# Middle block of a four-layer kernel: where the preparation of the second sampling stands among the rows

## The chip, the cores and the metric

The kernel runs on one core of one Trainium2 chip. The metric is the device time of one execution in microseconds (us); lower is better. TensorE is PE in the profile (its weight loads are PEld), VectorE is DVE, ScalarE is ACT, GpSimd is POOL, and SP issues plain DMAs.

## The reference

Two images of 128 channels and 48 by 48 points go through four residual layers, each on a group norm of its input. Layer 0 and layer 2 are deformable samplings: offsets are computed from the input, four corners are gathered for each of 9 taps and each point, weighted and summed. Layer 1 is an involution with a 7 by 7 window whose weights come from the input. Layer 3 is attention over the 2304 points with 8 heads.

```
x = x + L0(gn(x))   # 1x1 conv, offsets, bilinear gather of 9 taps, depthwise sum
x = x + L1(gn(x))   # h = relu(batchnorm(w1 x)); wgt = w2 h  (128 x 49 maps)
                    # out += wgt[:, :, i, j] * xpad[:, :, i:i+H, j:j+W]   for 49 taps
x = x + L2(gn(x))   # om = conv3x3(x): 18 offsets, 9 masks; g = bilinear gather at tap + offset
                    # out = sum over taps of w_dc[tap] @ (g * sigmoid(mask))
x = x + L3(gn(x))   # softmax(q k / 4) v, then wo
```

## The kernel before

The program is three blocks, one after the other, with a barrier between them (line 626 ends the middle one): `sampling_layer` (layer 0), `middle_layer` (layer 1, layer 2 of image 0, and the preparation of layer 2 of image 1) and `attention_layer` (layer 3; it also gathers and sums layer 2 of image 1, from the table, indices and weights that the middle block has prepared). Each engine's program in the middle block is one loop over `step`, and the order of work on an engine is the order of the code in that loop; engines wait for one another by semaphores.

**Rows.** Steps 0 to 83 are the 84 rows of layer 1 (12 chunks of 384 points, 7 rows ky of the window each; chunks 0 to 5 are image 0). In a row PE makes 7 taps of weights (`weights`, L1035, in threes, called trios here), DVE multiplies each with the shifted input (`multiply`, L830), one engine adds three of the seven products to three others (`sum_row`: POOL at L634, or DVE at L839 for rows from `INDEX_AT - 1` = 55 on), and PE adds the four left into one bank by transposes (`add`, L1050), three rows later. After a chunk's seventh row its sum is turned back (`turn_back`, L1060) and added to x (`into_x`, L845, at the step with (step - 3) % 7 == 0), and `statistics` (L850) takes its moments one step later.

**Preparation of layer 2 for image b**, counted in steps from `NORM2_AT` = (46, 85): statistics of the image (`gather_stats`, `means`, `variance`, `root`), normalised image (`normalised`, L883), five groups of token transposes (`turn_tok`, L1079, copied by ACT in `take_tok`, L714, and written to a table in DRAM by SP, L676), the 3x3 convolution for offsets and masks in two rounds (`offsets`, L1089, copied in `take_offsets`, L719), their transposes (`turn_offsets`, L1102), `add_base` (L890), `take_mask` (L724), `indices` (L899 to L915, the gather's index at L913), `weights_of` (L921 to L928). For image 0 these use one PSUM bank, `SIDE`, so each group of tokens waits until the one before it has been copied. Inside a step, `side(step, 0)` stands on PE between the trios and `side(step, 1)` behind the row's transposes; ACT's loop has the same two places.

**Sampling of image 0**: 18 tiles of 128 points; tile t has the steps `GATHER_AT` + 2t and + 2t + 1 (`GATHER_AT` = 61). POOL gathers 9 taps in three groups (`fetch`, L646) from three steps before `GATHER_AT`; ACT scales corners (L743), DVE mixes them (`mix`, L942), PE turns each group into the SIDE bank (`turn_samples`, L1122), ACT takes it (`take_turned`, L755), PE multiplies with w_dc (`combine`, L1133) and DVE adds (`add_sample`, L950; `sample_stats`, L957). A tile's slot of corners is free for the tile two further on once PE has turned it. From tile `LATE` on, DVE does more of the mixing, and ACT and PE less. The loop has `STEPS` = 98 steps, so 14 steps (84 to 97) follow the last row; they finish the tiles and prepare image 1.

The constants that place all this, as they stand before:

```
NORM2_AT = (NCH * K7 + LAG + 1, B * NCH * K7 + 1)
INDEX_AT = NORM2_AT[0] + 10
GATHER_AT = INDEX_AT + 5
STEPS = GATHER_AT + 2 * TILES + 1
LATE = (B * NCH * K7 - GATHER_AT) // 2 + 2
```

## Time and profile before

| | |
|---|---|
| median of 3 runs | 2139.8 us (2138.97 to 2140.18) |
| profiled execution, its own time | 2140.26 us |
| its span, first to last instruction | 2138.5 us |
| busy, share of the span | PE 79%, DVE 82%, ACT 55%, POOL 50% |
| granted TensorE clock, mean | 0.874 (1.0 is 2.4 GHz, 0.5 is 1.2 GHz) |

The profile is of one execution. Its page has the busy share of each engine, the span in 40 slices, and the costliest groups of instructions by line; the trace behind it answers for any stretch, line or engine. Times in it are counted from the span's first instruction. A busy share over the whole span mixes stages with different limits, so the stretches of the middle block are read one by one.

### The profile page before, as it was taken

The page shows a single profiled execution, that of the slowest core. Times are in us where ns is not written, and L with a number is a line of the kernel's source. Part 1 is how long each engine was busy: PE and PEld are TensorE (multiplying, and loading weights), DVE is VectorE, ACT ScalarE, POOL GpSimd, SP SyncE. Part 2 cuts the span into 40 slices and gives each one's busy share as a digit, 9 for nine tenths or more (in the row PEclk, how much of TensorE's full clock was granted, in tenths as well). Part 3 has the DMA queues.
Part 4 walks back from the last instruction along what each step waited for, and adds up shares of the span by engine and source line. Part 5 has one row for each costly group of instructions (what it writes and reads, how often), then busy time and mean ns, then how long its engine had stood idle before and what let it go on. Part 6 is the DMA issues. An engine that isn't in the chain of part 4 may idle for free.

```text
span 2138.5 us, 35520 instructions
## 1 busy us (share of the span) xinstructions
PE 1690.1 (79%) x11841; PEld 898.8 (42%) x11841; DVE 1749.9 (82%) x4137; ACT 1183.1 (55%) x3185; POOL 1074.6 (50%) x1232
## 2 busy tenths in 40 slices
PE   4222123249988899966899999999999999999998
PEld 2111112125554476654455555555444444444433
DVE  5888889878999799955888888888888888888871
ACT  3222222210000177764488888888677777777777
POOL 3777777726666377773777777775030000000000
PEclk8555555559999899998799999999999999999999
DMA  8777677720001166672534334432011011111101
GB/s 274 210 210 211 209 207 210 210 59 1 1 1 37 51 186 177 179 245 64 143 104 112 112 95 112 111 103 60 15 25 30 12 23 29 23 23 25 19 2 45
DMA packets 90856, 212.15 MB, mean 99 GB/s; under 512 B 18513, under 2 KB 43825, under 8 KB 90545
## 3 DMA queue, kind: packets, MB, share of 16 engines
q0 software_dynamic: 51840, 169.91, 26.9%
q1 hardware_dynamic: 38832, 39.97, 8.3%
q8 instruction: 94, 1.54, 0.3%
q14 instruction: 90, 0.73, 0.1%
HBM read 175.21 MB, written 13.37 MB: 88 GB/s over the span
## 4 chain that ended last, share of the span: by engine, by line
PE 45%; ACT 4%; DVE 2%; issue 2%; POOL 1%; DMA 0%; SPq 0%; ACTq 0%; POOLq 0%
PE ps L1859 14%; PE ps L1821 14%; PE ps L1837 11%; ACT l_e L1567 2%; PE ps L1917 2%; DVE l_mx L1691 1%; PE ps L1907 1%; PE ps L1844 1%; ACT corner L1538 1%; PE ps L1871 1%; PE ps L1877 0%; POOL corner L1425 0%; PE ps L1898 0%; POOL l_part L1434 0%; PE ps L1884 0%
## 5 line engine op out<-in xcount | busy, mean ns | idle before, releaser
L1691 DVE TENSOR_REDUCE l_mx<-ps 128x1 f32<-128x384 f32 x1728 | 835.8, 548 | 125.3 <-PE ps L1837 125.0
L1567 ACT ACTIVATE l_e<-ps 128x384 f32<-128x384 f32 x1728 | 726.8, 512 | 213.1 <-PE ps L1821 210.7
L1837 PE MATMUL ps<-l_ka,l_qs 96*128 96x384 bf16 x1728 | 573.3, 334 | 15.0 <-DMA l_qs<-l_part 8.8
L1821 PE MATMUL ps<-l_qs,l_ks 99*128 99x384 bf16 x1728 | 564.2, 331 | 4.8 <-ACT l_part L1594 1.6
L830 DVE SCALAR_TENSOR_TENSOR m_prod<-ps,c_b,pad 128x384 f32<-128x384 f32 x588 | 323.6, 607 | 39.8 <-PE ps L1035 38.6
L1859 PE MATMUL ps<-l_e,l_v_s 128*32 128x384 f32 x3456 | 333.4, 492 | 2.0 <-ACT l_e L1567 1.0
L549 PE MATMUL ps<-c_ident,l_samp 128*128 128x128 f32 x324 | 77.6, 424 | 312.4 <-DVE x_map L417 294.7
L1821 PEld LDWEIGHTS ps<-l_qs,l_ks 99*128 99x128 bf16 x1728 | 165.8, 97 | 360.5 <-ACT l_e L1567 190.3
L1464 POOL CAST l_nsp<-l_nm 128x3 bf16<-128x3 f32 x96 | 18.3, 191 | 522.2 <-DVE l_nm L1696 491.2
L259 POOL DMA_INDIRECT corner<-table,idx x216 | 204.8, 948 | 92.8 <-issue 64.6
L1035 PE MATMUL ps<-red,c_w 32*128 32x384 f32 x1176 | 193.1, 570 | 40.0 <-DVE m_prod L830 35.4
L398 DVE SCALAR_TENSOR_TENSOR ps<-corner,wts,ps 128x128 f32<-128x128 f32 x648 | 187.5, 351 | 37.0 <-ACT ps L335 31.8
L646 POOL DMA_INDIRECT corner<-table,idx x162 | 174.5, 1077 | 75.0 <-issue 46.6
L1837 PEld LDWEIGHTS ps<-l_ka,l_qs 96*128 96x128 bf16 x1728 | 169.8, 98 | 96.6 <-DVE l_mx L1691 38.7
L634 POOL TENSOR_TENSOR m_prod<-m_prod 128x1152 f32<-128x1152 f32 x55 | 144.7, 2631 | 118.2 <-DVE m_prod L830 118.1
L1425 POOL DMA_INDIRECT corner<-table,idx x162 | 156.3, 965 | 95.0 <-PE ps L1837 31.5
L549 PEld LDWEIGHTS ps<-c_ident,l_samp 128*128 128x128 f32 x324 | 64.2, 224 | 327.4 <-DVE l_samp L409 309.6
L335 ACT ACTIVATE ps<-corner,wts 128x128 f32<-128x128 f32 x216 | 68.4, 358 | 196.0 <-DMA corner<-table,idx 196.0
L1859 PEld LDWEIGHTS ps<-l_e,l_v_s 128*32 128x32 f32 x3456 | 111.7, 109 | 101.2 <-issue 68.2
L743 ACT ACTIVATE corner<-corner,wts 128x128 f32<-128x128 f32 x441 | 136.8, 392 | 23.5 <-DMA corner<-table,idx 23.3
L1050 PE MATMUL ps<-c_ident,m_prod 128*128 128x128 f32 x1008 | 147.5, 293 | 1.3 <-DVE m_prod L839 0.9
L1050 PEld LDWEIGHTS ps<-c_ident,m_prod 128*128 128x128 f32 x1008 | 119.3, 150 | 62.5 <-issue 56.5
(212 smaller groups left out, 1886.1 us busy)
## 6 DMA issues: line engine op xcount, KB each, us to landing
corner<-table,idx POOLq DMA_INDIRECT x540, 3.7
l_ka<-l_part SPq DMA_DIRECT2D x96, 72.0 KB
l_ks<-l_part SPq DMA_DIRECT2D x96, 72.0 KB
table<-l_tok SPq DMA_DIRECT2D x8, 640.0 KB, 7.3
table<-red SPq DMA_DIRECT2D x8, 640.0 KB, 6.2
l_qs<-l_part SPq DMA_DIRECT2D x90, 48.0 KB
l_qs<-l_part SPq DMA_DIRECT2D x96, 24.0 KB
out<-x_map SPq DMA_DIRECT2D x12, 192.0 KB, 1.9
```

The costliest lines, as they stand in the source:

```text
L259: nc.gpsimd.indirect_dma_start(corners[slot][:, k, :], None, from_row[b], bass.IndirectOffsetOnAxis(ap=idx[:, i * K2 + k:i * K2 + k + 1], ...
L398: last = nc.vector.scalar_tensor_tensor(into, corners[slot][:, k, j * 128:(j + 1) * 128], wts[:, w:w + 1], into, ALU.mult, ALU.add)
L646: nc.gpsimd.indirect_dma_start(corner[:, i % 2, k, :], None, from_row[0], bass.IndirectOffsetOnAxis(ap=idx[:, i * K2 + k:i * K2 + k + 1], ...
L830: nc.vector.scalar_tensor_tensor(prod[:, slot, j, :].rearrange("p (r w) -> p r w", w=W), ps[:, tap % W_RING, 0:CH].rearrange("p (r w) -> p ...
L1035: last = nc.tensor.matmul(ps[:, tap % W_RING, 0:CH], g["w2"][RED * j:RED * (j + 1), ky, half, :], red_of(c)[RED * j:RED * (j + 1), :], sta ...
L1050: last = nc.tensor.matmul(ps[:, ACC, i * 128:(i + 1) * 128], prod[:, row % RING7, j, i * 128:(i + 1) * 128], g["ident"][:, :], start=(ky = ...
L1425: nc.gpsimd.indirect_dma_start(corner[:, j % 2, k, :], None, g["table2"], bass.IndirectOffsetOnAxis(ap=g["idx2"][:, at:at + 1], axis=0),). ...
L1567: nc.scalar.activation(e[:, w % 2, i, :], ps[:, st_bank(at), 0:QC], ACT.Exp).then_inc(s["st_free"], 1)
L1691: nc.vector.tensor_reduce(mx[:, ga % MAX_SLOTS, u // NQC, u % NQC:u % NQC + 1], ps[:, ab_bank(at), 0:CH], AX.X, ALU.max) \
L1821: nc.tensor.matmul(ps[:, bank, 0:QC], ks[:, head % 2, kt * 128:(kt + 1) * 128], qs[:, gb % 3, j * QC:(j + 1) * QC], start=True, stop=True) \
L1837: nc.tensor.matmul(ps[:, bank, 0:CH], qs[0:KROWS, ga // CT % 3, q0:q0 + 128], ka[:, head % 2, k0:k0 + CH], start=True, stop=True).then_inc ...
L1859: last = nc.tensor.matmul(ps[32 * i:32 * i + 32, AV, 0:QC], v_s[:, (gb * CT + i) // NQC % 2, 2 * at + h, :], e[:, w % 2, h * CT + i, :], s ...
```

## The change

All of it is in `middle_layer`. The steps at which parts stand are now written in three tables, in half steps u = 2 (step - NORM2_AT[b]) + slot.

- `GATHER_AT` goes from 61 to 56 (the first gather from step 58 to 53), `STEPS` from 98 to 93, `LATE` from 13 to 16. DVE sums rows from 52 on (before, from 55).
- `statistics` stands in the same step as `into_x`. `gather_stats` and `variance` share the first step, `root` and `means` come in that step, `normalised` in the next.
- For image 0, the first round of the offsets stands ahead of the tokens and the second behind them; two groups of tokens share a half step.
- For image 0, `indices` stands in the step of the second `add_base`, two parts at a product, and `weights_of` in the next step.
- For image 1, the offsets come first, from half step 3, and the tokens behind them (half steps 7 to 11). `turn_offsets` moves from half steps 17 and 18 to 7 and 8, `indices` from step 94 to step 89.

```diff
-INDEX_AT = NORM2_AT[0] + 10
-GATHER_AT = INDEX_AT + 5
+GATHER_AT = NORM2_AT[0] + 10
+VECTOR_AT = GATHER_AT - 4
+OFFSETS_AT = ((3, 4, 5, 8, 9, 10), (3, 4, 5, 6))
+TURN_OFFSETS_AT = ((11, 12), (7, 8))
+TOKENS_AT = ((6, 6, 7, 7, 8), (7, 8, 9, 10, 11))
...
-            return row >= INDEX_AT - 1
+            return row >= VECTOR_AT
...
                     if j == 6 and q > 0 and q % K7 == 0 and q < ALL_ROWS - LAG:
                         into_x(q // K7 - 1)
-                    if j == 6 and q > 1 and q % K7 == 1 and q < ALL_ROWS - LAG:
                         statistics(q // K7 - 1)
...
-                        if at == 1:
+                        if at == 0 and j < 3:
                             gather_stats(b, j)
-                        if at == 2:
-                            variance(b, j)
-                        if at == 3 and j in (1, 3):
+                        if at == 0 and j > 3:
+                            variance(b, j - 4)
+                        if at == 1 and j in (1, 3):
                             normalised(b, j // 2)
-                        if at == 9 - b and j == 6:
+                        if at == TURN_OFFSETS_AT[b][0] // 2 and j == 6:
                             add_base(b, 0)
-                        if at == 10 - b and j == 2 - b:
+                        if at == TURN_OFFSETS_AT[b][1] // 2 and j == 2 - b:
                             add_base(b, 1)
-                        if b and at == 9:
-                            if j == 2:
-                                for part in range(K7):
-                                    indices(b, part)
+                        if at == TURN_OFFSETS_AT[b][1] // 2 and j == 2 and b:
+                            for part in range(K7):
+                                indices(b, part)
+                        if at == TURN_OFFSETS_AT[b][1] // 2 and b:
                             weights_of(b, j - 3)
-                        if not b and at == 11:
-                            indices(b, j)
-                        if not b and at == 12:
+                        if at == TURN_OFFSETS_AT[b][1] // 2 and j > 2 and not b:
+                            indices(b, 2 * (j - 3))
+                            indices(b, 2 * (j - 3) + 1)
+                        if at == TURN_OFFSETS_AT[b][1] // 2 + 1 and not b:
                             weights_of(b, j)
...
                 def turn_tok(b, q):
-                    pe.wait_ge(s["norm2"], 2 * b + 2)
+                    if b == 0 and q == 0:
+                        pe.wait_ge(s["offs"], 1)
...
                 def offsets(b, rd, taps):
-                    if b == 0 and taps[0] == 0:
+                    if rd == 0 and taps[0] == 0:
+                        pe.wait_ge(s["norm2"], 2 * b + 2)
+                    if b == 0 and rd and taps[0] == 0:
                         pe.wait_ge(s["tok"], TOKS)
-                        pe.wait_ge(s["offs"], rd)
```

PE, preparation of image 0, before: the token transposes (`c_ident,pad`) stand one group to half a step between trios (`c_w`) and rows' transposes (`m_prod`), and all are ahead of the offsets, which begin three rows behind the last one shown.

```order
L1079 MATMUL ps<-c_ident,pad 128x128 x4
L1035 MATMUL ps<-red,c_w 128x384 x6
L1050 MATMUL ps<-c_ident,m_prod 128x128 x9
L1079 MATMUL ps<-c_ident,pad 128x128 x4
L1035 MATMUL ps<-red,c_w 128x384 x3
L1050 MATMUL ps<-c_ident,m_prod 128x128 x3
L1079 MATMUL ps<-c_ident,pad 128x128 x4
L1035 MATMUL ps<-red,c_w 128x384 x3
L1050 MATMUL ps<-c_ident,m_prod 128x128 x9
L1079 MATMUL ps<-c_ident,pad 128x128 x4
L1035 MATMUL ps<-red,c_w 128x384 x3
L1079 MATMUL ps<-c_ident,pad 128x128 x4
```

PE at the same place now: three parts of the offsets (`c_w_om`) stand there, without a step between them, and the tokens follow behind the last row shown.

```order
L1034 MATMUL ps<-red,c_w 128x384 x6
L1049 MATMUL ps<-c_ident,m_prod 128x128 x9
L1090 MATMUL ps<-pad,c_w_om 32x384 x9
L1034 MATMUL ps<-red,c_w 128x384 x3
L1049 MATMUL ps<-c_ident,m_prod 128x128 x3
L1090 MATMUL ps<-pad,c_w_om 32x384 x9
L1034 MATMUL ps<-red,c_w 128x384 x3
L1049 MATMUL ps<-c_ident,m_prod 128x128 x9
L1090 MATMUL ps<-pad,c_w_om 32x384 x9
L1034 MATMUL ps<-red,c_w 128x384 x3
L1049 MATMUL ps<-c_ident,m_prod 128x128 x3
L1079 MATMUL ps<-c_ident,pad 128x128 x8
```

What moved: the convolution's first half stands directly behind the normalised image and the tokens behind it, and three long pieces stand among the trios of two rows.

PE behind the last row, before: from the mean's matmul (`n_mv,c_gavg`) on, groups of a tile (`corner`), their combination (`m_turned`), tokens (`pad`) and the first offsets (`c_w_om`).

```order
L1068 MATMUL ps<-n_mv,c_gavg 128x2
L1122 MATMUL ps<-c_ident,corner 128x128 x18
L1133 MATMUL ps<-m_turned,c_w_dc 128x128 x9
L1079 MATMUL ps<-c_ident,pad 128x128 x4
L1122 MATMUL ps<-c_ident,corner 128x128 x6
L1079 MATMUL ps<-c_ident,pad 128x128 x4
L1122 MATMUL ps<-c_ident,corner 128x128 x6
L1079 MATMUL ps<-c_ident,pad 128x128 x4
L1122 MATMUL ps<-c_ident,corner 128x128 x6
L1133 MATMUL ps<-m_turned,c_w_dc 128x128 x9
L1079 MATMUL ps<-c_ident,pad 128x128 x8
L1122 MATMUL ps<-c_ident,corner 128x128 x6
```

PE at the same place now, from the same matmul on.

```order
L1067 MATMUL ps<-n_mv,c_gavg 128x2
L1123 MATMUL ps<-c_ident,corner 128x128 x9
L1090 MATMUL ps<-pad,c_w_om 32x384 x15
L1123 MATMUL ps<-c_ident,corner 128x128 x9
L1090 MATMUL ps<-pad,c_w_om 32x384 x12
L1123 MATMUL ps<-c_ident,corner 128x128 x9
L1134 MATMUL ps<-m_turned,c_w_dc 128x128 x9
L1090 MATMUL ps<-pad,c_w_om 32x384 x27
L1123 MATMUL ps<-c_ident,corner 128x128 x6
L1103 MATMUL ps<-c_ident,m_offc 128x3x32 x3
L1079 MATMUL ps<-c_ident,pad 128x128 x4
L1123 MATMUL ps<-c_ident,corner 128x128 x6
```

What moved: the offsets stand between the groups of tile 15 and are complete ahead of tile 16; their transposes (`m_offc`) and the tokens stand among the groups of tile 16. Before, the mean's matmul stood behind tile 12, now behind tile 14.

## Rows read from the trace of the kernel before

**Rows 1.** Stretches: us; busy us of PE, PEld, DVE, ACT, POOL; clock; DMA.

```profile
660.00:735.20 75.20, 65.94 (x476) 36.23 (x474) 58.87 (x110) 7.17 (x13) 26.01 (x10) 0.95 0.12 36
735.20:756.60 21.40, 17.13 (x81) 10.20 (x80) 19.18 (x38) 9.92 (x32) 16.63 (x15) 0.63 0.53 159
756.60:909.90 153.30, 143.90 (x1131) 106.87 (x1129) 149.82 (x318) 111.02 (x353) 116.01 (x106) 0.99 0.62 181
909.90:936.40 26.50, 15.65 (x116) 13.46 (x115) 15.76 (x53) 17.79 (x54) 19.86 (x20) 0.91 0.67 192
936.40:965.40 29.00, 23.00 (x171) 15.72 (x173) 12.09 (x45) 17.07 (x51) 21.99 (x24) 0.90 0.91 297
965.40:990.70 25.30, 18.71 (x132) 13.52 (x126) 13.20 (x45) 10.14 (x28) 0.01 (x1) 0.87 0.06 20
```

**Rows 2.** POOL's timeline: start, us, line, [idle before, what ended it].

```profile
735.71 0.97 POOL L646 DMA_INDIRECT corner<-table,idx  x1 [19.80 <-DVE idx L913]
...
906.13 1.54 POOL L646 DMA_INDIRECT corner<-table,idx  x1 [1.83 <-PE ps L1122]
...
964.47 0.95 POOL L646 DMA_INDIRECT corner<-table,idx  x1 [0.30 <-issue]
```

**Rows 3.** DVE's timeline around and behind the last row.

```profile
909.33 0.60 DVE L830 SCALAR_TENSOR_TENSOR m_prod<-ps,c_b,pad 128x384 f32<-128x384 f32 x1
...
921.35 0.55 DVE L850 BATCH_NORM_STATS2 n_bst<-x_map 128x6 f32<-128x384 f32 x1
...
935.60 0.87 DVE L883 TENSOR_SCALAR pad<-x_map,n_gm,n_rstd 128x1152 f32<-128x1152 f32 x1
...
990.41 0.29 DVE L957 BATCH_NORM_STATS2 n_bst<-x_map 128x6 f32<-128x128 f32 x1
```

**Rows 4.** PE's timeline, preparation of image 0.

```profile
687.13 0.60 PE L1079 MATMUL ps<-c_ident,pad 128*128 128x128 f32 x4
687.66 0.92 PE L1035 MATMUL ps<-red,c_w 32*128 32x384 f32 x6
688.51 1.20 PE L1050 MATMUL ps<-c_ident,m_prod 128*128 128x128 f32 x9
...
692.85 2.14 PE L1089 MATMUL ps<-pad,c_w_om 128*32 128x384 f32 x18
694.91 0.92 PE L1035 MATMUL ps<-red,c_w 32*128 32x384 f32 x6
...
716.89 0.81 PE L1102 MATMUL ps<-c_ident,m_offc 96*128 96x96 f32 x6
```

**Rows 5.** L830, steps 46 to 57: what ended DVE's idle time, us, times.

```profile
  PE ps L1035: 15.8, 11
```

**Rows 6.** DVE's adding of two rows, one tile apart.

```profile
764.82 1.35 DVE L839 TENSOR_TENSOR m_prod<-m_prod 128x1152 f32<-128x1152 f32 x1
...
777.52 1.34 DVE L839 TENSOR_TENSOR m_prod<-m_prod 128x1152 f32<-128x1152 f32 x1
```

**Rows 7.** Stretch: DVE busy, second add_base to indices of image 1.

```profile
974.85:978.65 3.80, 3.52 (x10) 0.67 0.00 0
```

**Rows 8.** Groups behind the last row: count, busy us, mean ns, idle before <-releaser.

```profile
L1122 PE MATMUL ps<-c_ident,corner 128*128 128x128 f32 x126 | 19.2, 296 | 16.5 <-ACT m_turned L755 15.5 <-DVE x_map L950 1.0
L1089 PE MATMUL ps<-pad,c_w_om 128*32 128x384 f32 x108 | 13.4, 523 | 0.0
L714 ACT COPY red<-ps 128x512 f32<-128x512 f32 x5 | 2.8, 583 | 3.5 <-PE ps L1079 3.5
```

**Rows 9.** SP's table writes: image 0 (four), then the last two of image 1.

```profile
DMA to landing us min/median/max: 3.4/4.9/6.8
...
DMA to landing us min/median/max: 9.2/10.8/12.3
```

**Rows 10.** PE's timeline, last group and combination of tile 17.

```profile
986.30 0.85 PE L1122 MATMUL ps<-c_ident,corner 128*128 128x128 f32 x6 [0.66 <-ACT m_turned L755]
987.71 2.28 PE L1133 MATMUL ps<-m_turned,c_w_dc 128*128 128x128 f32 x18 [0.57 <-ACT m_turned L755]
```

More of the change, by code:

```diff
@@ L758, in side @@
                     for b in range(B):
-                        at = step - NORM2_AT[b]
-                        if at == 2 and slot == 1:
+                        u = 2 * (step - NORM2_AT[b]) + slot
+                        if u == 1:
                             root(b)
-                        if at >= 4 and 2 * (at - 4) + slot < TOKS:
-                            take_tok(b, 2 * (at - 4) + slot)
-                        n = 2 * at + slot - 13
-                        if n == (2, 1)[b]:
-                            take_offsets(b, 0)
-                        if n == (5, 3)[b]:
-                            take_offsets(b, 1)
-                        if n == (6, 4)[b]:
-                            take_mask(b, 0)
-                        if n == (7, 5)[b]:
-                            take_mask(b, 1)
+                        for q in range(TOKS):
+                            if u == TOKENS_AT[b][q]:
+                                take_tok(b, q)
+                        for rd in range(ROUNDS):
+                            if u == OFFSETS_AT[b][(rd + 1) * len(OFFSETS_AT[b]) // ROUNDS - 1]:
+                                take_offsets(b, rd)
+                            if u == TURN_OFFSETS_AT[b][rd]:
+                                take_mask(b, rd)
                 relu(0)
@@ L982, in beside @@
                         into_x(CHS - 1)
-                    if j == 6 and step == ALL_ROWS + 1:
                         statistics(CHS - 1)
@@ L1138, in side @@
                     for b in range(B):
-                        at = step - NORM2_AT[b]
-                        if at == 1 and slot == 1:
+                        u = 2 * (step - NORM2_AT[b]) + slot
+                        if u == 1:
                             means(b)
-                        if at >= 4 and 2 * (at - 4) + slot < TOKS:
-                            turn_tok(b, 2 * (at - 4) + slot)
-                        n = 2 * at + slot - 13
-                        if b == 0 and 0 <= n < 6:
-                            offsets(b, n // 3, range(n % 3 * 3, n % 3 * 3 + 3))
-                        if b and 0 <= n < 4:
-                            offsets(b, n // 2, range(n % 2 * 5, min(K2, n % 2 * 5 + 5)))
-                        if n == (6, 4)[b]:
-                            turn_offsets(b, 0)
-                        if n == (7, 5)[b]:
-                            turn_offsets(b, 1)
+                        for rd in range(ROUNDS):
+                            if u == TURN_OFFSETS_AT[b][rd]:
+                                turn_offsets(b, rd)
+                        for q in range(TOKS):
+                            if u == TOKENS_AT[b][q]:
+                                turn_tok(b, q)
+                        parts = len(OFFSETS_AT[b]) // ROUNDS
+                        taps = -(-K2 // parts)
+                        for n, at in enumerate(OFFSETS_AT[b]):
+                            if u == at:
+                                offsets(b, n // parts, range(n % parts * taps, min(K2, (n % parts + 1) * taps)))
                 def sample(step, place):
```

## The prediction

> **What bounds the kernel now.** The page's chain of waits does not reach back past the barrier at the end of the middle block, so I read that block by stretches, starting from the table of windows [rows 1]. The block ends with DVE's last statistic at 990.7 us [rows 3]; the attention behind it is not edited, and I keep its 1147.8 us (2138.5 - 990.7) as they are. So the question is what end the block gets.
>
> It shows four regimes. From 660.0 to 735.2 (steps 46 to 57, image 0's preparation) PE is the busiest: 65.9 of 75.2 us [rows 1], and DVE's products lose 15.8 us waiting for PE's weights [rows 5]. The gather starts at 735.7, when the index is there [rows 2]. From 756.6 to 909.9 (rows 61 to 83) DVE is busy 149.8 of 153.3 us [rows 1], so there the row's length is DVE's work. Behind the last product (909.9, called E) come 80.8 us in which no engine is near full: PE has 15.7, 23.0 and 18.7 us of work in 26.5, 29.0 and 25.3 [rows 1]. The limit there is a chain through engines that work in order: PE's tile groups wait 15.5 us in all for ACT's copies [rows 8], the gather goes on to 965.4 [rows 2], and only then do the last two tiles follow the offsets.
>
> Price list, from start to start where rows follow one another [rows 4]: a token group 0.53, a trio of weights 0.85, an offsets part of three taps 2.06, a turn of offsets 0.8; a row's transposes 1.4 (nine last 1.20, three a third of that); ACT's token copy 0.58 [rows 8].
>
> **Part 1: rows 46 to 52 instead of 46 to 57.** Nothing is removed: five token groups, six offsets parts, two turns and the index arithmetic now lie on seven rows. PE has in them, from the burst of 24 transposes that opens row 46 (660.2): burst 2.8, mean 0.4, 14 trios 11.9, five rows' transposes 7.1, offsets 12.4, tokens 2.7, turns 1.5, together 38.8 us. To this come waits with nothing behind them on PE's queue to fill in: the offsets wait for the normalised image (DVE's second half is done about 1.7 us after PE gets there), two tokens and the second round wait for a copy (0.75 each, the copy and its signals: 2.3), and the second turn waits for `add_base` and the mask, behind a table load on ACT (2.0). Behind each of these waits stand the weights of the next products, so DVE waits too. PE is through at 660.2 + 44.8 = 705.0. DVE then has five products of row 52 (2.7), the second `add_base` with the indices (3.8, [rows 7]) and `into_x` with `statistics` (1.1). The gather starts at about 713, where before it was 735.7; row 53 starts where row 58 stood at 735.2. **-22.2 us.** Bounds: without the waits 707; with the waits doubled 719.
>
> Two edits here cost nothing. The first token group now waits for the first round's copy; a trio and three transposes (1.3 us) stand between, and the copy takes 0.58. If ACT were late, the weights behind the token would be late with it. The table of image 0 is written from about 689, when the last token is copied, and lands by 697 [rows 9]; the index arithmetic covers it until 713, where the gather waits for both.
>
> **Part 2: five more rows with the gather.** From its start to E there were 26 rows in 174.7 us; now there are 31. A pair of such rows (one tile) takes 12.70 us [rows 6], so five more cost **+31.8 us**. The price holds a row's sum on DVE (1.35, so the three sums that leave POOL are in it) and half a tile's mixing, which the steps behind E did before. POOL's spare time in these rows hides the gather (it waits for PE's free slot, 1.83 us at 906.13 [rows 2]); PE's tile groups are hidden by DVE. So E moves from 909.9 to about 919.5: the rows end later, not earlier. Parts 1 and 2 alone lose 9.6 us.
>
> **Part 3: statistics beside `into_x`.** 0.55 us [rows 3] moves ahead of the point where DVE waits for PE's burst, at up to eleven boundaries. Where there is such a wait it costs nothing, where not it moves nothing: 0 to -5. I take **-1**, since DVE hardly waits in rows 61 to 83 and the rows before are mostly DVE's too.
>
> **Part 4: nine steps behind the last row instead of 14.** Four tiles are left (14 to 17) instead of six and a half. Times from the new E:
> - Three rows' transposes, chunk 11 turned back, `into_x`, `statistics`: done at +8.2. Before it was +12.0 [rows 3], since ACT had a whole half tile of corners ahead of its copy.
> - Tile 14's third group and combination stand ahead of the mean (+13.0); variance +13.9, table load and root +15.0, two halves of normalising (0.87 each [rows 3], the corners' mixing between) +17.2. Before this was at 936.5, +26.6 [rows 3].
> - Then PE in its order: offsets 12.3 (13.4 with slow pieces [rows 8]), two groups and the combination of tile 15 4.4, tiles 16 and 17 9.0 (a group of six 0.75, a combination 2.2 [rows 10]), turns 1.5, tokens 2.7: 29.9 us. Waits for ACT's copies: 6.5, about half of the 15.5 of before, because tile 15's are hidden behind offsets. DVE's last add and statistic: +54.4.
> - The gather is no limit now: three tiles are left at E - 10, and tile 17's last group waits for the slot of tile 15, which PE frees behind the offsets (+25.6); it lands at about +33, and tile 17 is only turned from +47.
> - The tokens are last now: the fifth group is copied at +49.1, and SP's write lands 6.8 us behind its issue [rows 9], so +56.3. SP waits for it before the barrier. This is late next.
> - Some of it runs at 1.2 GHz, as before (0.91, 0.90, 0.87 [rows 1]: twice what is missing to 1.0, over the three stretches, is 17 us at the lower level). A like share of 56 us with PE three quarters busy costs some 3 us.
>
> The stretch goes from 80.8 to about 59.5: **-21.3 us**. Bounds: 53 without PE's waits, 67 with the low clock longer and the write slow.
>
> **Sum.** -22.2 + 31.8 - 1 - 21.3 = -12.7 us. From the profiled execution's own 2140.3 us (its span of 2138.5 and 1.8 around it; 0.5 over the median of the runs) that is **2127.5 us**, 0.6% less.
>
> **A rule about the last write.** In the trace the table's writes land after 3.4 to 6.8 us where no gather runs, and after 9.2 to 12.3 where one does [rows 9]; I took 6.8, because I place the gather's end 15 us before the write. The Trainium skill (DMA: Bandwidth & Descriptors, "Issuing engines are not separate DMA queues") says that DMAs of all engines run on the same 16 DMA engines and interleave, whoever starts them. By that rule a gather still going at the write would bring 12.3 and the sum to -7.2; the trace agrees with it, and it is the first rival.
>
> **Rivals.**
> 1. *The last write collides, or the low clock stays longer behind the rows.* 12.3 instead of 6.8 adds 5.5; the clock, at 0.63 as from 735.2 to 756.6 [rows 1] instead of 0.89, would add about 5. For it: the tail stays full of short waits. Against it: nothing is gathered for 15 us by my times. The time is 2133 to 2140. Chance 0.17.
> 2. *PE's waits close.* If the copies are always ready, rows 46 to 52 give 6 more and the tail ends at 53: 2127.5 - 6 - 6 = 2115.5 at the most, 2120 for half of it. For it: PE's queue has other work between most of them. Against it: one bank, SIDE, for image 0. Chance 0.16.
> 3. *Slower: PE at 1.2 GHz in rows 46 to 52.* The 38.8 us of PE work there would about double if all of it ran at the lower level. Losing 12.7 us takes a third of it at that level; a half costs 19.4 and gives 2147. For it: behind the preparation the clock fell to 0.63, with PE busy 80% [rows 1]. Against it: before, with PE busy 88%, it stood at 0.95, and now PE is 87% busy. Chance 0.05.
> 4. *The change does nothing net*: five rows with the gather cost more than counted, as tile 0's corners come late for row 54, where ACT and DVE must have them 11 us after the gather's start, as before. Then 31.8 becomes 40 and the time 2136 to 2142. Chance 0.04.
>
> **The numbers.** The forecast's own case (2122 to 2133) has 0.58. The range of 2118 to 2137 takes in most of rivals 1 and 2 and leaves out the ends. This kernel's runs tell changes of about 0.2% (4.3 us) from none. Faster by more: 0.58 + 0.16 + 0.11 of rival 1 = 0.85. Within: 0.09. Slower: 0.06.
>
> **What would show it.** Right: gather's start at 710 to 718; the last product at 915 to 923, later than before; offsets of image 1 complete about 35 us behind it; the last instruction of the block 57 to 62 us behind it; SP waiting a few us for the last write. Wrong: granted clock under 0.9 between 660 and 705; products in rows 56 to 83 waiting more than some 5 us for PE; the stretch behind the rows over 68 us.

## The result, and the profile after

| | before | after |
|---|---|---|
| median of five runs | 2139.8 us (2138.66 to 2140.44) | 2129.73 us (2128.89 to 2131.18) |
| ratio | | 0.9955, 95% interval 0.994 to 0.9969 |
| span of the profiled execution | 2138.5 us | 2129.4 us |
| granted clock, mean | 0.874 | 0.875 |

The change is 10.1 us faster; forecast were 12.3 (2127.5 against a median of 2139.8). The same stretches as in [rows 1], now with the borders where the changed kernel has them:

```profile
661.50:714.80 53.30, 43.26 (x323) 22.06 (x320) 35.26 (x71) 7.21 (x13) 17.35 (x7) 0.93 0.17 50
...
770.30:924.35 154.05, 145.60 (x1131) 108.05 (x1130) 149.49 (x317) 111.09 (x354) 113.92 (x104) 0.98 0.60 177
924.35:945.40 21.05, 14.16 (x99) 11.79 (x99) 10.59 (x34) 12.24 (x36) 13.56 (x13) 0.84 0.53 156
945.40:966.40 21.00, 19.07 (x164) 10.97 (x158) 6.63 (x25) 9.07 (x25) 7.25 (x7) 1.00 0.36 104
966.40:983.10 16.70, 9.24 (x72) 7.98 (x72) 8.93 (x30) 7.37 (x21) 0.00 (x0) 1.00 0.52 158
```

Image 0's preparation takes 53.3 us where it took 75.2. The last product's end (E) is now at 924.35 us instead of 909.93: the rows end 14.4 us later. Behind E the middle block takes 58.7 us instead of 81.0 (to ACT's first instruction of the attention block, in both). In those last three stretches PE is busy for 14.16 + 19.07 + 9.24 = 42.5 us, where it was 57.4 in [rows 1]: 14.9 of the 22.3 us that the tail lost are PE's work on two and a half tiles that now lies ahead of E, and 7.4 are idle time of PE.

POOL's timeline shows the gather's start (735.71 in [rows 2]) and end (964.47 + 0.95 there):

```profile
715.32 0.97 POOL L649 DMA_INDIRECT corner<-table,idx  x1 [7.58 <-DVE idx L913]
...
955.14 0.95 POOL L649 DMA_INDIRECT corner<-table,idx  x1 [0.30 <-issue]
```

What ended DVE's idle time ahead of its products (us in total, times, longest): first in image 0's preparation (15.8 in [rows 5]), then from row 56 to E, and from row 56 to E in the kernel before.

```profile
DVE m_prod L830 <- PE ps L1034: 17.6, 11, 2.9
```

```profile
DVE m_prod L830 <- PE ps L1034: 7.2, 6, 2.2
```

```profile
DVE m_prod L830 <- PE ps L1035: 7.1, 7, 2.2
```

The five rows that now run with the gather, 53 to 57, then the rows from 58 to E (174.7 us before, from the second and third stretch of [rows 1]); behind them, the same waits of DVE's products in the five rows alone:

```profile
714.82:749.87 35.05, 30.27 (x189) 21.25 (x192) 30.87 (x62) 19.71 (x65) 26.94 (x26) 0.81 0.61 180
749.87:924.35 174.48, 164.20 (x1280) 121.99 (x1281) 169.89 (x361) 125.10 (x399) 129.49 (x118) 0.98 0.61 178
```

```profile
DVE m_prod L830 <- PE ps L1034: 4.1, 3, 2.2
```

PE's timeline in image 0's preparation: its waits for the normalised image, for the last token's copy and for the mask. Two more waits for token copies, of 0.68 us each, lie between the first and the second row shown.

```profile
671.80 2.14 PE L1090 MATMUL ps<-pad,c_w_om 128*32 128x384 f32 x18 [2.51 <-DVE pad L883]
...
690.66 2.14 PE L1090 MATMUL ps<-pad,c_w_om 128*32 128x384 f32 x18 [0.68 <-ACT red L717]
...
705.69 0.88 PE L1103 MATMUL ps<-c_ident,m_offc 96*128 96x96 f32 x6 [1.33 <-ACT m_mk L727]
```

The tail (what stands behind E) on PE, from its timeline: means, first and last offsets, last combination. Below them stands PE's group of tile turns over the whole tail, to be read against the first line of [rows 8].

```profile
939.96 0.28 PE L1067 MATMUL ps<-n_mv,c_gavg 128*128 128x2 f32 x2
...
943.90 3.43 PE L1090 MATMUL ps<-pad,c_w_om 128*32 128x384 f32 x30 [1.75 <-DVE pad L883]
...
955.07 6.01 PE L1090 MATMUL ps<-pad,c_w_om 128*32 128x384 f32 x54
...
976.96 2.27 PE L1134 MATMUL ps<-m_turned,c_w_dc 128*128 128x128 f32 x18 [0.57 <-ACT m_turned L758]
```

```profile
L1123 PE MATMUL ps<-c_ident,corner 128*128 128x128 f32 x90 | 13.3, 293 | 5.1 <-ACT m_turned L758 4.0 <-DVE x_map L950 1.1
```

Its end, from the timelines of DVE (last statistic), ACT (last token copied, then the attention block) and SP (the four table writes), and from SP's waits:

```profile
979.66 0.29 DVE L957 BATCH_NORM_STATS2 n_bst<-x_map 128x6 f32<-128x128 f32 x1
```

```profile
973.85 0.59 ACT L717 COPY red<-ps 128x512 f32<-128x512 f32 x1
...
983.09 1.28 ACT L1528 ACT_TABLE_LOAD   x1 [6.19 <-PEq L629]
```

```profile
972.39 4.79 SPq L679 DMA_DIRECT2D table<-red  x4
```

```profile
SPq L683 <- DMA table<-red: 5.5, 1, 5.5
```

DVE is done at 979.95, the next block begins at 983.09: the 3.1 us between them are SP's wait for its last write. For the kernel before, [rows 9] has only the last two of image 1's four table writes; all four, from SP's view:

```profile
DMA to landing us min/median/max: 5.6/8.5/12.3
```

All kernels of this study in one table, from their traces: row 0's first product is the zero of the second and third column (it starts at 465.6 to 468.3 us, in code that no kernel here changes), E that of the last two. All but the first column are in us.

| kernel | median, us | gather starts | E | gather ends | block ends |
|---|---|---|---|---|---|
| before | 2139.8 | 268.2 | 442.4 | +55.5 | +81.0 |
| after | 2129.73 | 247.1 | 456.2 | +31.7 | +58.7 |
| the change again | 2131.43 | 248.8 | 455.9 | +34.9 | +61.9 |
| image 1's chain only | 2142.62 | 268.4 | 442.2 | +66.1 | +83.7 |
| the same, spread | 2136.68 | 268.4 | 442.2 | +60.3 | +77.5 |
| image 0 only | 2135.83 | 247.1 | 456.1 | +29.6 | +63.4 |
| statistics late | 2134.9 | 248.2 | 456.8 | +34.9 | +61.9 |
| tokens among offsets | 2129.71 | 247.1 | 456.1 | +32.2 | +58.2 |
| tokens one slot earlier | 2129.41 | 247.0 | 456.0 | +31.7 | +57.7 |
| fill the wait | 2131.2 | 247.2 | 456.2 | +31.6 | +57.3 |
| gather from row 55 | 2128.97 | 248.5 | 445.1 | +49.3 | +67.1 |
| row 55, round 2 late | 2131.01 | 249.7 | 447.5 | +47.0 | +70.4 |
| gather from row 54 | 2126.89 | 250.2 | 449.6 | +39.8 | +59.8 |
| row 54 again | 2126.55 | 250.5 | 449.4 | +40.1 | +59.9 |

### The profile page after: what moved, and what is told of

Its sections match the earlier page's. It is cut to its first block, busy times and chain, and to the rows that moved or that the text cites. A ratio compares the mean times of both kernels' runs of the same rounds, so it can differ in the third digit from the quotient of the medians.

```text
span 2129.4 us, 35567 instructions
## 1 busy us (share of the span) xinstructions
PE 1685.4 (79%) x11868; PEld 897.5 (42%) x11868; DVE 1744.8 (82%) x4113; ACT 1191.2 (56%) x3212; POOL 1070.0 (50%) x1229
## 4 chain that ended last, share of the span: by engine, by line
PE 45%; ACT 4%; DVE 2%; issue 2%; POOL 1%; DMA 0%; SPq 0%; ACTq 0%; POOLq 0%
PE ps L1860 14%; PE ps L1822 14%; PE ps L1838 11%; ACT l_e L1568 2%; PE ps L1918 2%; DVE l_mx L1692 1%; PE ps L1908 1%; PE ps L1845 1%; ACT corner L1539 1%; PE ps L1872 1%; POOL l_part L1435 0%; PE ps L1878 0%; POOL corner L1426 0%; PE ps L1899 0%; PE ps L1885 0%
## 5 line engine op out<-in xcount | busy, mean ns | idle before, releaser
L1838 PE MATMUL ps<-l_ka,l_qs 96*128 96x384 bf16 x1728 | 571.6, 333 | 14.4 <-DMA l_qs<-l_part 8.8
L830 DVE SCALAR_TENSOR_TENSOR m_prod<-ps,c_b,pad 128x384 f32<-128x384 f32 x588 | 325.0, 612 | 43.7 <-PE ps L1034 42.4
L552 PE MATMUL ps<-c_ident,l_samp 128*128 128x128 f32 x324 | 77.5, 423 | 312.7 <-DVE x_map L420 295.1
L401 DVE SCALAR_TENSOR_TENSOR ps<-corner,wts,ps 128x128 f32<-128x128 f32 x648 | 187.6, 352 | 36.9 <-ACT ps L338 31.7
L637 POOL TENSOR_TENSOR m_prod<-m_prod 128x1152 f32<-128x1152 f32 x52 | 136.9, 2632 | 117.3 <-DVE m_prod L830 117.2
L746 ACT ACTIVATE corner<-corner,wts 128x128 f32<-128x128 f32 x468 | 143.6, 392 | 18.7 <-DMA corner<-table,idx 18.7
```

What stands on the lines that cost most here:

```text
L401: last = nc.vector.scalar_tensor_tensor(into, corners[slot][:, k, j * 128:(j + 1) * 128], wts[:, w:w + 1], into, ALU.mult, ALU.add)
L830: nc.vector.scalar_tensor_tensor(prod[:, slot, j, :].rearrange("p (r w) -> p r w", w=W), ps[:, tap % W_RING, 0:CH].rearrange("p (r w) -> p ...
L1838: nc.tensor.matmul(ps[:, bank, 0:CH], qs[0:KROWS, ga // CT % 3, q0:q0 + 128], ka[:, head % 2, k0:k0 + CH], start=True, stop=True).then_inc ...
```

## The experiments

**Which half of the change gives the gain.** My first theory, read off the two traces: E moves the wrong way, so the whole gain is the shorter order of image 1's chain. Two kernels take one half each; both keep a chunk's statistics beside `into_x`. (Edits are shown against the changed kernel, unless another is named.) Chain only:

```diff
-GATHER_AT = NORM2_AT[0] + 10
-VECTOR_AT = GATHER_AT - 4
-OFFSETS_AT = ((3, 4, 5, 8, 9, 10), (3, 4, 5, 6))
-TURN_OFFSETS_AT = ((11, 12), (7, 8))
-TOKENS_AT = ((6, 6, 7, 7, 8), (7, 8, 9, 10, 11))
+GATHER_AT = NORM2_AT[0] + 15
+VECTOR_AT = GATHER_AT - 6
+OFFSETS_AT = ((13, 14, 15, 16, 17, 18), (3, 4, 5, 6))
+TURN_OFFSETS_AT = ((19, 20), (7, 8))
+TOKENS_AT = ((8, 9, 10, 11, 12), (7, 8, 9, 10, 11))
...
```

> Only image 1's preparation runs as in the change (statistics at once, offsets before the tokens, nine steps fewer behind the rows); image 0's preparation, the statistics of each chunk and the gather from row 61 are as before, except that the statistics come directly behind into_x. Theory (the whole gain is the shorter tail behind the rows; compressing image 0's preparation and gathering from row 53 loses): the last product ends at about 910 us as before, the gather ends near 965 us as before and is what the tail then waits for, the block ends 64 to 67 us behind the last product, at 974 to 977 us, and the time is 2123 to 2127 us, faster than the change itself. Rival (the tail is shorter because the gather started earlier and left fewer tiles behind the rows): the tail stays over 72 us and the time is 2131 us or more, slower than the change.

Image 0 only (`STATS_AT` puts image 1's statistics and means one step later, as before):

```diff
-OFFSETS_AT = ((3, 4, 5, 8, 9, 10), (3, 4, 5, 6))
-TURN_OFFSETS_AT = ((11, 12), (7, 8))
-TOKENS_AT = ((6, 6, 7, 7, 8), (7, 8, 9, 10, 11))
-STEPS = GATHER_AT + 2 * TILES + 1
+OFFSETS_AT = ((3, 4, 5, 8, 9, 10), (13, 14, 15, 16))
+TURN_OFFSETS_AT = ((11, 12), (17, 18))
+TOKENS_AT = ((6, 6, 7, 7, 8), (8, 9, 10, 11, 12))
+STATS_AT = (0, 1)
+STEPS = NORM2_AT[1] + 10
...
```

> Image 0's preparation in seven rows and the gather from row 53 as in the change; image 1's preparation as before (14 steps behind the rows). Theory: the last product ends at about 924 us as in the change, the tail keeps most of the old length because it is a chain through image 1's preparation (70 to 81 us), and the time is 2138 to 2147 us, no faster than before. Rival (the earlier gather is what shortens the tail): the tail is 60 to 66 us and the time 2128 to 2134 us, close to the change.

The theory fell in both. The chain alone is slower than before: 2142.62 us, ratio 1.0016 (1.0007 to 1.0025). Image 0 alone is faster than before: 2135.83 us, 0.9985 (0.9976 to 0.9994), with a tail of 63.4 us although its chain has the old order; the tail is the one that the rival gave, the time lies between the two forecasts. In the chain-only trace a likely reason stands in the timelines of PE (its offsets) and POOL (its wait for a tile slot):

```profile
929.25 6.33 PE L1100 MATMUL ps<-pad,c_w_om 128*32 128x384 f32 x54
935.51 0.88 PE L1133 MATMUL ps<-c_ident,corner 128*128 128x128 f32 x6
936.31 3.43 PE L1100 MATMUL ps<-pad,c_w_om 128*32 128x384 f32 x30
```

```profile
936.66 0.94 POOL L650 DMA_INDIRECT corner<-table,idx  x1 [7.42 <-PE ps L1133]
```

Offsets stand ahead of the tiles on PE, PE turns no tile meanwhile, no slot comes free, and the gather ends 66.1 us behind E instead of 55.5; the tiles then follow it. So I formed a second theory: an order that lets the gather run would give the gain without an earlier gather. It changes two tables of the chain-only kernel:

```diff
-OFFSETS_AT = ((13, 14, 15, 16, 17, 18), (3, 4, 5, 6))
-TURN_OFFSETS_AT = ((19, 20), (7, 8))
-TOKENS_AT = ((8, 9, 10, 11, 12), (7, 8, 9, 10, 11))
+OFFSETS_AT = ((13, 14, 15, 16, 17, 18), (3, 6, 9, 12))
+TURN_OFFSETS_AT = ((19, 20), (15, 16))
+TOKENS_AT = ((8, 9, 10, 11, 12), (5, 7, 8, 10, 11))
```

> The run with image 1's chain alone, with its offsets one part behind each tile group instead of in four half steps in a row (tokens and turns between them, the gather still from row 58 as before). Theory (the chain alone was slow because 12 us of offsets stood ahead of the tiles and held up their gather; what is left to gather sets the tail, and an order that lets it run gives much of the change's gain without an earlier gather): the gather ends at 963 to 967 us counted as before, the tail is 67 to 73 us and the time 2127 to 2133 us. Rival (with six and a half tiles left behind the rows no order of the chain helps; the earlier gather is needed): the tail stays at 77 us or more and the time at 2136 us or more.

2136.68 us, 0.9985 (0.9976 to 0.9994); the gather still ends 60.3 us behind E and the tail is 77.5 us. The rival holds, for the two orders tried: with six and a half tiles behind the rows the tail stays long. Against the kernel before on the same chips, image 0's half gives 3.5 us (2139.33 to 2135.83), the chain's half loses 3.3 (2139.33 to 2142.62) or, spread, gives 2.6 (2139.3 to 2136.68); together they give 10.1, and 7.9 in the change's second run (2139.3 to 2131.43, below). So the change's order of image 1's chain loses 3.3 us without the earlier gather, and gives 4.4 to 6.6 with it: the earlier gather makes the room behind the rows in which that order counts. No run puts the spread order behind the earlier gather.

**Statistics beside `into_x`.**

```diff
                         into_x(q // K7 - 1)
-                        statistics(q // K7 - 1)
+                        if q // K7 % NCH == 0:
+                            statistics(q // K7 - 1)
+                    if j == 6 and q > 1 and q % K7 == 1 and q < ALL_ROWS - LAG and q // K7 % NCH:
+                        statistics(q // K7 - 1)
```

> The change with one part undone: the statistics of a chunk come one step behind into_x again, except for the last chunk of an image, which its preparation needs. Theory (the move is worth nothing: what is saved at the step's end is waited for elsewhere): within 1 us of the change. Rival (part 3 of the prediction: each of eleven boundaries hides half a microsecond): 1 to 5 us slower than the change, with row 46 starting that much later.

2134.9 us, 0.9976 (0.9967 to 0.9985): 3.5 to 5.2 us over the change. In the traces E is only 0.6 to 0.9 us later, row 46 stands within 0.1 us of the change's, and the tail equals that of the change's second trace (61.9). By the traces the move is worth under 1 us. The other 2 us of the profiled difference to that second trace lie ahead of row 0, in code that is the same; why row 0 starts there at 468.3 us and not at 466.2 stays open.

**The last write.** The tables put image 1's tokens at half steps 4 to 8, then at 6 to 10, instead of 7 to 11:

```diff
-TOKENS_AT = ((6, 6, 7, 7, 8), (7, 8, 9, 10, 11))
+TOKENS_AT = ((6, 6, 7, 7, 8), (4, 5, 6, 7, 8))
```

> The change with image 1's five token groups one by one among its offsets and turns instead of behind them. Theory (SP's last table write is what the barrier waits for at the end, by some 3 us): the last token is copied 3 us or more earlier, the write lands before the last combination, and the time is 2 to 3 us shorter than the change's. Rival (PE's in-order queue sets the end, and a token group ahead of an offsets part delays it by as much as it gains): within 1 us of the change, or slower.

> The change with image 1's five token groups one slot earlier, not three as in the run with the tokens among the offsets. Theory (SP's last write holds the barrier some 3 us behind the last statistic, and the tokens need only leave about one tile group earlier): the block ends within 1 us of the last statistic, and the time is 2 to 3 us shorter than the change's. Rival (any token group ahead of the tile groups delays the last combination as much, as with the tokens among the offsets): within 1 us of the change.

2129.71 us, 0.9954 (0.9941 to 0.9968), and 2129.41 us, 0.9949 (0.9936 to 0.9963): the change's time both times. Half of the theory holds: with the tokens among the offsets SP has no write to wait for at the end and waits 7.5 us for the others instead, and the next block begins 0.3 us behind the last statistic. But this statistic now comes 57.9 us behind E instead of 55.6. PE's and SP's rows:

```profile
968.33 3.68 PE L1134 MATMUL ps<-m_turned,c_w_dc 128*128 128x128 f32 x18 [0.63 <-ACT m_turned L758]
```

```profile
SPq L629 <- PEq L629: 7.5, 1, 7.5
```

Tile 16's combination begins 46.3 us behind E instead of 44.7, and takes 3.68 us where the same 18 instructions take 2.27 at the full clock. The three token groups that now stand among the offsets cost the 1.6 us (0.53 each), and for part of the combination the clock is at 1.2 GHz (0.60 over it), as in the second of the two kernels, where it takes 3.83 us.

**The low clock behind the rows.** 18 transposes of the identity, whose results nothing reads, stand on PE ahead of `turn_back`, where PE waits 2.4 us:

```diff
                     if step == ALL_ROWS:
+                        pe.wait_ge(s["products"], ALL_ROWS * K7)
+                        for i in range(18):
+                            nc.tensor.transpose(ps[:, 5, 0:128], g["ident"][:, :], g["ident"][:, :])
                         turn_back(CHS - 1)
```

> The change with 18 extra transposes of the identity on PE, into a PSUM bank that nothing reads then, at the place behind the last row where PE waits 2.4 us for the copy of the last chunk. They compute nothing that is used. Theory (the stretch at clock 0.59 that begins some 8 us behind the last product follows PE's idle time ahead of it, and costs the tail about 3 us): the granted clock stays at 1.0 there, the means and the normalised image come 2 to 3 us earlier, and the time is 2 to 3 us shorter than the change's. Rival (the clock falls anyway, or the chain waits for other engines): the same time, or up to 1 us longer by the transposes themselves.

2131.2 us, 0.9956 (0.9943 to 0.997): no gain. PE's timeline:

```profile
928.71 2.13 PE L1192 MATMUL ps<-c_ident 128*128 128x128 f32 x18
...
937.31 0.28 PE L1067 MATMUL ps<-n_mv,c_gavg 128*128 128x2 f32 x2
...
941.97 5.12 PE L1090 MATMUL ps<-pad,c_w_om 128*32 128x384 f32 x30 [2.48 <-DVE pad L883]
```

Counted from E, the means come 2.5 us earlier, and the stretch at 0.59 is gone; but behind PE's next wait (2.48 us) the first offsets run partly at 1.2 GHz (0.67 over them), 5.12 us instead of 3.43, and by their end 0.1 us are left of it. The low stretch was moved, not removed. The block still ends 1.4 us sooner behind E than in the change's first trace, because SP's last write lands in 6.5 us instead of 7.8.

**The change again**, on one chip with the row 54 kernel below.

> The change itself, run beside the other two on the same chip: 2128 to 2132 us, and the same places of the low clock in the tail as in its first trace, or others.

2131.43 us, 0.9964 (0.995 to 0.9977). The windows behind E (clock in the seventh column), first of the change's first trace, then of this one:

```profile
931.35:938.35 7.00, 5.76 (x30) 5.02 (x31) 2.54 (x8) 4.13 (x14) 4.88 (x7) 0.59 0.68 201
938.35:945.35 7.00, 4.52 (x37) 3.41 (x39) 4.97 (x18) 5.80 (x17) 4.31 (x4) 0.92 0.51 152
945.35:952.35 7.00, 6.95 (x63) 3.31 (x54) 0.85 (x4) 1.60 (x5) 4.34 (x4) 1.00 0.51 142
```

```profile
929.13:936.13 7.00, 5.76 (x28) 4.99 (x29) 2.54 (x8) 3.78 (x12) 4.81 (x6) 0.56 0.64 187
936.13:943.13 7.00, 5.49 (x27) 4.72 (x28) 4.02 (x14) 5.85 (x17) 2.91 (x4) 0.50 0.49 141
943.13:950.13 7.00, 7.00 (x48) 2.74 (x45) 1.80 (x7) 0.89 (x3) 3.74 (x4) 0.72 0.38 112
```

One program, two tails, 58.7 and 61.9 us: in the second the clock stays low through the tile's combination and into the first offsets.

```profile
942.63 5.62 PE L1090 MATMUL ps<-pad,c_w_om 128*32 128x384 f32 x30 [0.78 <-DVE pad L883]
```

These offsets end 26.1 us behind E, in the first trace 23.0. That is the whole difference: from there on the two tails take equally long. A difference of up to 3 us between tails of two kernels here is therefore no evidence about their order.

**How many rows the preparation should have.** Two rows more, with one part at each half step:

```diff
-GATHER_AT = NORM2_AT[0] + 10
+GATHER_AT = NORM2_AT[0] + 12
...
-OFFSETS_AT = ((3, 4, 5, 8, 9, 10), (3, 4, 5, 6))
-TURN_OFFSETS_AT = ((11, 12), (7, 8))
-TOKENS_AT = ((6, 6, 7, 7, 8), (7, 8, 9, 10, 11))
+OFFSETS_AT = ((4, 5, 6, 12, 13, 14), (3, 4, 5, 6))
+TURN_OFFSETS_AT = ((15, 16), (7, 8))
+TOKENS_AT = ((7, 8, 9, 10, 11), (7, 8, 9, 10, 11))
```

> The change with image 0's preparation spread over two more rows (one offsets part, token group or turn per half step) and the gather from row 55 instead of 53. Theory (each row that runs with the gather costs 6.7 us, a row of the preparation about 5 when PE's waits are covered, and a tile left over for the tail about 6.4): the gather starts at about 721 us, the last product ends at 914 to 917 us instead of 924, the tail is 63 to 66 us instead of 58.7, and the time is 2126 to 2130 us, at or a little under the change's. Rival (what image 0's preparation lost to waits is not won back by two more rows): the last product ends at 920 us or later and the time is 2133 us or more.

2128.97 us, 0.9945 (0.9932 to 0.9959), the same as the change within the interval. The products' waits for PE in the preparation:

```profile
DVE m_prod L830 <- PE ps L1034: 10.4, 11, 2.4
```

17.6 us became 10.4, with the clock at 1.00 in all of the preparation, so two more rows delay the gather by 1.3 us only, and E comes 11.1 us earlier. The tail, with the one tile more that is then left behind the rows, is 8.4 us longer than in the change's first trace and 5.2 than in its second. In this kernel's tail POOL waited 3.9 and 6.1 us for slots behind the offsets, so image 1's tables were changed too:

```diff
-OFFSETS_AT = ((4, 5, 6, 12, 13, 14), (3, 4, 5, 6))
-TURN_OFFSETS_AT = ((15, 16), (7, 8))
-TOKENS_AT = ((7, 8, 9, 10, 11), (7, 8, 9, 10, 11))
+OFFSETS_AT = ((4, 5, 6, 12, 13, 14), (3, 4, 9, 10))
+TURN_OFFSETS_AT = ((15, 16), (13, 14))
+TOKENS_AT = ((7, 8, 9, 10, 11), (5, 6, 7, 8, 9))
```

> The kernel that gathers from row 55, with image 1's second round of offsets moved behind tile 15's groups, its tokens among tiles 14 and 15 and its turns beside tile 17. Theory (in the tail PE's offsets hold up the turning of tile 15, and with it the slots into which the gather of tile 17 goes: POOL waited 3.9 and 6.1 us for them): the gather ends 4 to 6 us earlier relative to the last product, the tail is 61 to 64 us instead of 67.1, and the time is 2123 to 2126 us, the shortest so far. Rival (the tail is PE's and ACT's queues, whatever stands first): the gather ends earlier, but the tail stays at 66 to 69 us and the time at 2128 to 2131 us.

2131.01 us, 0.9954 (0.994 to 0.9967). The gather ends 2.3 us earlier behind E, the tail is 3.3 us longer, with the clock at 0.57, 0.50 and 0.71 in its second to fourth seven us, so the orders were not told apart. Between the two, one row more:

```diff
-GATHER_AT = NORM2_AT[0] + 10
+GATHER_AT = NORM2_AT[0] + 11
...
-OFFSETS_AT = ((3, 4, 5, 8, 9, 10), (3, 4, 5, 6))
-TURN_OFFSETS_AT = ((11, 12), (7, 8))
-TOKENS_AT = ((6, 6, 7, 7, 8), (7, 8, 9, 10, 11))
+OFFSETS_AT = ((4, 5, 6, 10, 11, 12), (3, 4, 5, 6))
+TURN_OFFSETS_AT = ((13, 14), (7, 8))
+TOKENS_AT = ((7, 7, 8, 9, 9), (7, 8, 9, 10, 11))
```

> Image 0's preparation in eight rows instead of the change's seven, and the gather from row 54. Theory (in seven rows PE's queue waits so often that most of a further row costs nothing: with nine rows the gather started only 1.3 us later than with seven): the gather starts within 1.5 us of the change's, counted from the first row, the last product ends 4 to 6 us earlier, the tail grows by 3 to 5 us, and the time is 2127 to 2130 us. Rival (the waits go only with the ninth row): the last product ends less than 2 us earlier and the time is 2131 us or more.

> The gather from row 54 again, beside the change on the same chip. Theory (its gain over the change is real: the last product 6 us earlier, a tail about 1 us longer): 2125 to 2128 us, 2 to 4 us under the change in the same call. Rival (its first trace had the low clock at lucky places): within 1.5 us of the change.

2126.89 us (2125.96 to 2127.91), 0.9936 (0.9923 to 0.995); again, beside the change on one chip, 2126.55 us (2125.2 to 2127.24), 0.9939 (0.9926 to 0.9953), where the change had 2129.9 to 2133.75. This is the fastest version, 4.9 us under the change beside it. Its reason is only partly the one expected: the gather starts 3.1 us later (1.7 on one chip), outside the 1.5 that I gave, and the products wait as long as in the change (its row of DVE's waits, then POOL's and DVE's timelines):

```profile
DVE m_prod L830 <- PE ps L1034: 17.2, 11, 3.1
```

```profile
717.73 0.97 POOL L649 DMA_INDIRECT corner<-table,idx  x1 [9.52 <-DVE idx L913]
```

```profile
916.00 0.61 DVE L830 SCALAR_TENSOR_TENSOR m_prod<-ps,c_b,pad 128x384 f32<-128x384 f32 x1
...
975.96 0.29 DVE L957 BATCH_NORM_STATS2 n_bst<-x_map 128x6 f32<-128x128 f32 x1
```

E comes 6.6 and 6.5 us earlier than in the change's two traces. Half a tile more stands behind the rows, and the last statistic ends 4.0 us later behind E than in the change's first trace; but SP's write is no longer last (976.25 is DVE's end, and the next block begins at 976.52), so the tail is 59.9 us, between the change's 58.7 and 61.9. A part of the gain may be the clock, which no run here holds fixed: in both traces of this kernel rows 61 to 83 run at 1.00 and take 151.9 us, in the two of the change at 0.98 and 0.99, and take 154.0 and 153.1.

```profile
764.70:916.61 151.91, 142.42 (x1134) 105.39 (x1134) 149.98 (x319) 108.79 (x346) 115.99 (x105) 1.00 0.62 181
```

## Why the prediction was right, and where it was off

- **Part 1** (-22.2 us, gather at about 713): right. From row 46 to row 53 the changed kernel takes 53.35 us, 21.9 less than the 75.2 of before, and the gather starts at 715.32, of which 0.7 are a later row 0. The clock of this stretch is 0.93, and 1.00 up to 707, so rival 3 is out. The waits that were counted for PE, 6.0 us, are 5.9 (2.5, three of 0.7, 1.3). The products' waits grew a little, 15.8 to 17.6 us, on seven rows instead of twelve; in the run from row 55, with nine rows and one part at a half step, they are 10.4. In the change's second trace the seven rows take 55.0 us, 1.6 more.
- **Part 2** (+31.8): the step that was mis-sized. From the gather's first row to E there are now 31 rows in 209.5 us, before 26 in 174.7: **+34.8** (+32.9 in the second trace). Row by row all of it stands in rows 53 to 57, which take 35.1 us; from row 58 to E the change needs 174.5 us, before 174.7. In the five rows DVE is busy 30.9 us, near the 31.8 that the pair of 12.70 us [rows 6] gives. The other 4.1 us are its products' waits for PE's weights, at a mean clock of 0.81, and the forecast had put them at nothing by taking PE's work there as hidden behind DVE. The rows from 56 on wait 7.2 us for PE where 5 was the mark that I set; but the kernel before waits 7.1 us in the same rows and the change's second trace 4.8, so this mark told nothing of the change. E is 14.4 us later, not 9.6.
- **Part 3** (-1): not seen. By row 45 five of the boundaries have passed, and the row starts 188.4 us behind row 0 in both kernels. Row 46 starts 0.8 us later than before, since the last of image 0's statistics (0.56 us) now stands ahead of it. In the run that undoes the move E comes 0.6 to 0.9 us later; so it is worth under 1 us, and where is open.
- **Part 4** (-21.3): right in sum, -22.3 in the first trace and -19.2 in the second. Its marks, predicted and found in the first trace, behind E: means +13.0 and +15.6, normalised +17.2 and +19.5 (the offsets start at 943.90), offsets complete +35 and +36.7, last token copied +49.1 and +50.1, last statistic +54.4 and +55.6, end +59.5 and +58.7. The waits of PE's tile groups for ACT's copies fell from 15.5 us [rows 8] to 4.0. The last write is "late next" as said, 3.1 us behind DVE; it landed 7.8 us behind its issue, over the 6.8 taken, though no gather ran any more. The rule about the last write was read from too few rows: image 1 has four table writes before, all beside a running gather, and the first two landed after 5.6 and 7.7 us (5.6 is their least time, above), so 9.2 to 12.3 is not what a gather always brings. What I had not seen is that this part hangs on Part 1: the same chain without the earlier gather loses 3.3 us or, spread, gains 2.6.
- **The sum**: +14.4 for E, -22.3 for the tail, -1.2 in the attention block, which I had held fixed: -9.1 in the profiled spans, -10.1 in the medians, -12.7 forecast. Part 2 misses by 3.0 us, Part 1 by 0.3, Part 3 and a later row 0 by 2.5; the tail and the attention block give 2.2 of it back, the attention block's 1.2 by luck. Of rival 1 the write did not collide; the clock did fall behind the rows: in the three stretches of seven us shown above, 3.4 us of full-speed time are missing in the first trace (0.41 and 0.08 of seven) and 8.5 in the second (0.44, 0.50 and 0.28), where 3 were allowed. (The forecast's own numbers, 17 of 80.8 us at the lower level and PE three quarters busy, give 4.4 for 56 us, not 3.) Of rival 2, the copies' waits in rows 46 to 52 did not close; behind the rows PE's tile groups wait 4.0 us for them where 6.5 were counted, so there they closed in part. Rival 4 would have had 40 for the five rows.

## What to carry to other kernels

Work that moves from a tail in between the rows is paid there at the rows' price: take that price from the rows in which it will stand, with their waits, and not from a pair further on. Here the five new rows cost 7.0 us each; the pair had given 6.35. When work is packed into fewer steps of an in-order queue, ask what each part waits for: here one row more than the change took gave 3 to 5 us, though two more were only even with it. A wait removed at the end of a chain gives nothing until the engine that is next has been read as well.

## What was not expected of the hardware

The clock in the tail differs between two executions of one program (0.59, 0.92, 1.00 and 0.56, 0.50, 0.72 above), it moves the end by 3 us, and filling a wait of PE's shifted the low stretch instead of removing it. The Trainium skill (TensorE: Matmul & The Clock Gate, "What's actually happening") says that the hardware's watch on PE's activity runs free of the kernel and is not started by it, so that the switch varies from run to run; the two traces agree with that, though none of them shows the watch itself.

The first half of image 0's normalising takes 2.10 us, the second 0.87 (2.17 in the kernel before). DVE's timeline, with image 1's two halves behind it, and POOL's sum beside the first:

```profile
667.81 2.10 DVE L883 TENSOR_SCALAR pad<-x_map,n_gm,n_rstd 128x1152 f32<-128x1152 f32 x1
...
670.87 0.87 DVE L883 TENSOR_SCALAR pad<-x_map,n_gm,n_rstd 128x1152 f32<-128x1152 f32 x1
...
941.98 0.88 DVE L883 TENSOR_SCALAR pad<-x_map,n_gm,n_rstd 128x1152 f32<-128x1152 f32 x1
...
942.97 0.87 DVE L883 TENSOR_SCALAR pad<-x_map,n_gm,n_rstd 128x1152 f32<-128x1152 f32 x1
```

```profile
666.66 2.62 POOL L637 TENSOR_TENSOR m_prod<-m_prod 128x1152 f32<-128x1152 f32 x1 [3.57 <-DVE m_prod L830]
```

The slow half ends 0.63 us behind POOL's sum (669.91 and 669.28). The Trainium skill (SBUF — State Buffer, "Who interferes with whom") says that an operation of DVE of this kind can run in a mode that uses a pair of ports shared with POOL; whoever issues first then holds the pair for its whole instruction, and the other blocks. The rows agree in the main: DVE's operation starts while POOL's runs and ends soon after it, and the three halves with no such sum beside them take 0.87 to 0.88. A full wait would leave 0.87 us behind POOL's end, not 0.63 (POOL's spans are rough), and no run here moved POOL's sum away to show it.
